# Finishing batch 1's attention inside the first sampling pass of a fused attention and deformable-convolution kernel

## The chip, the cores and the metric

The kernel runs on one core of a Trainium2 chip. The metric is the device time of one launch in microseconds (us). Its engines are TensorE (PE in the profile, its weight loads PEld), VectorE (DVE), ScalarE (ACT), GpSimd (POOL) and SyncE (SP), which here issues transfers. Each runs its own list of instructions in order, and they wait for each other on semaphores.

## The reference, cut to what matters

Two images (batch 0 and 1) of 128 channels and 32x32 pixels go through an attention layer and a block of two deformable convolutions:

```python
h = group_norm(x)
q, k, v = heads(qkv_w @ h + qkv_b)           # 8 heads of 16 channels, 1024 pixels
attn = softmax(q k^T / 4)
x = x + proj_w @ (attn v) + proj_b
residual = x
out = relu(group_norm(deform_conv(x, *offsets1(x), w_dc1)))    # 9 taps, bilinear samples
out = group_norm(deform_conv(out, *offsets2(out), w_dc2))
return relu(out + residual)
```

The offsets of a deformable convolution come from a 3x3 convolution of its own input.

## The kernel before, in words

**Attention.** Batch and heads make 4 groups of 4 heads: groups 0 and 1 are batch 0, groups 2 and 3 batch 1. A group is worked through in two half steps (512 query pixels each), a half step in 8 blocks `kt` of 128 key pixels. In a block TensorE makes 4 score tiles (L1165), ScalarE takes exp of each (L640), and TensorE multiplies the exps of the block before by v (L1176, four matmuls into four column strips). The score tiles go round three PSUM banks, so the fourth score of a block waits for the exp of the first. At the end of a half step ScalarE copies the result out of bank 6 (L633, `take_o`). The row maxima of later half steps are made in between (L1151, L1158, reduced by VectorE at L810); in the last half step, group 3, half 1, there are none left.

**The end of attention**, per batch: the sums of the exps are picked out of the results (`sums`, L1223), VectorE inverts them (`invert`, L851), four matmuls spread the inverse over the rows (`spread_out`, L1231), VectorE multiplies (`normalize`, L855), two halves are projected (`project`, L1237) and added to x (`add_x`, L861). For batch 0 this is done in blocks 1 to 4 of the last half step, for batch 1 after it, each piece between two items of a list named `FIRST` (cuts `POST_CUTS`).

**Sampling.** A deformable convolution is 4 passes `t` (2 layers x 2 batches). TensorE multiplies pixels by tap weights ("y" and "yc" items), VectorE makes the bilinear weights as products of two "tents" (`sample`, L988, L992), and TensorE multiplies both and sums in PSUM banks 0 to 2 (`accumulate`, L1342). A pass has 8 chunks `r`. The tents are made ahead of the pass: the offset convolution ("conv", L1250) is split into bf16 parts by VectorE, TensorE makes sampling points of three tap sets in two axes ("py" and "px", L1282), ScalarE takes the absolute distance to every row or column ("py" L668, 8 instructions; "px" L672, 4, or L674, 1), and VectorE cuts them (`cut_tents`, L969). `sample` of a pass waits for all six tents.

**The ring of items.** Every "y", "yc", "conv", "py", "px", "far", "gn" piece is an item `(kind, t, ...)` of the list `WORK`. TensorE makes the items in order (`make`), each into the next place of a ring of five PSUM banks, and each is emptied by VectorE or ScalarE, which go down the same list (`take`). "py", "px" and the second "y" of a pair belong to ScalarE, all others to VectorE. `FIRST` holds the items ahead of pass 0. Chunk `r` of pass `t` has its own items, made behind that chunk's `accumulate`, and most prepare the next chunks and the next pass.

## Time and profile before

| | us |
|---|---|
| median of 3 runs (490.7 to 492.97) | 491.89 |
| the profiled execution | 487.01 |
| its span in the profile | 485.2 |
| last half step, blocks 0 to 7, to the end of its last exp | 219.0 to 253.5 |
| first `accumulate` of pass 0 begins | 282.83 |
| third `accumulate` of pass 0 begins | 294.56 |

All times of rows are us from the start of the span of that one execution. An f32 matmul shows as two records, so x8 is four matmuls. A matmul's record ends later than the next begins; what one costs is read from start to start.

### The profile page before, as it was taken

The page shows a single profiled execution, that of the slowest core. Times are in us where ns is not written, and L with a number is a line of the kernel's source. Part 1 is how long each engine was busy: PE and PEld are TensorE (multiplying, and loading weights), DVE is VectorE, ACT ScalarE, POOL GpSimd, SP SyncE. Part 2 cuts the span into 40 slices and gives each one's busy share as a digit, 9 for nine tenths or more (in the row PEclk, how much of TensorE's full clock was granted, in tenths as well). Part 3 has the DMA queues.
Part 4 walks back from the last instruction along what each step waited for, and adds up shares of the span by engine and source line. Part 5 has one row for each costly group of instructions (what it writes and reads, how often), then busy time and mean ns, then how long its engine had stood idle before and what let it go on. Part 6 is the DMA issues. An engine that isn't in the chain of part 4 may idle for free.

```text
span 485.2 us, 7840 instructions
## 1 busy us (share of the span) xinstructions
PE 421.3 (87%) x3038; PEld 179.3 (37%) x3038; DVE 339.4 (70%) x477; ACT 232.9 (48%) x460; POOL 58.4 (12%) x114
## 2 busy tenths in 40 slices
PE   0757899998999999998997669989998999998990
PEld 0341012221122222222233255556655664565770
DVE  7677998886988899753346763767775686567723
ACT  1211058876787888786431921391318321840211
POOL 5130050540000000440000500000100000000000
PEclk9975579998999999999999859999999999998996
DMA  4299445770110000002000000000000000000101
GB/s 129 44 253 265 91 94 168 179 235 16 49 18 3 1 3 1 2 5 96 0 1 0 2 0 1 1 1 1 2 1 1 2 1 1 1 1 1 45 1 48
DMA packets 9562, 21.43 MB, mean 44 GB/s; under 512 B 3385, under 2 KB 5113, under 8 KB 8498
## 3 DMA queue, kind: packets, MB, share of 16 engines
q1 hardware_dynamic: 5650, 9.51, 7.7%
q0 software_dynamic: 2256, 7.57, 5.5%
q10 hardware_dynamic: 1616, 3.81, 2.7%
q8 instruction: 26, 0.43, 0.4%
q14 instruction: 14, 0.11, 0.1%
HBM read 13.41 MB, written 7.41 MB: 43 GB/s over the span
## 4 chain that ended last, share of the span: by engine, by line
PE 65%; DVE 18%; ACT 8%; DMA 5%; issue 2%; ACTq 1%; SPq 0%; DVEq 0%
PE ps L1342 15%; PE ps L1265 12%; DVE mx L810 11%; PE ps L1165 10%; PE ps L1176 9%; PE ps L1151 5%; PE ps L1250 4%; ACT arena L668 4%; DMA max_rows<-mxT 2%; PE ps L1273 2%; ACT arena L672 2%; PE ps L1231 2%; DMA arena<-k_rows 2%; DVE acc L851 1%; PE ps L1282 1%
## 5 line engine op out<-in xcount | busy, mean ns | idle before, releaser
L640 ACT ACTIVATE arena<-ps 128x512 f32<-128x512 f32 x256 | 137.8, 598 | 71.0 <-PE ps L1165 70.3
L810 DVE TENSOR_REDUCE mx<-ps 128x1 f32<-128x1024 f32 x128 | 149.7, 1217 | 22.3 <-PE ps L1158 19.3
L1342 PE MATMUL ps<-arena 128*128 128x140 f32 (+9 forms) x576 | 81.0, 296 | 6.7 <-DVE arena L988 6.7
L1165 PE MATMUL ps<-arena 98*128 98x512 bf16 x256 | 79.8, 395 | 5.8 <-ACT arena L640 3.2
L658 ACT COPY arena<-ps 128x512 f32<-128x512 f32 x32 | 18.7, 584 | 122.2 <-PE ps L1265 122.2
L1342 PEld LDWEIGHTS ps<-arena 128*128 128x128 f32 x576 | 70.3, 197 | 13.8 <-DVE arena L988 8.1
L1176 PE MATMUL ps<-arena 128*32 128x512 f32 x512 | 68.1, 604 | 0.1
L1265 PE MATMUL ps<-wdc_sb,flat 128*32 128x256 f32 x1024 | 64.5, 392 | 0.0
L1151 PE MATMUL ps<-arena 64*128 64x512 bf16 x128 | 47.9, 429 | 8.5 <-DVE mx L810 4.9
L1165 PEld LDWEIGHTS ps<-arena 98*128 98x128 bf16 x256 | 16.2, 98 | 80.0 <-ACT arena L640 64.8
L905 DVE COPY arena<-ps 128x512 f32<-128x512 f32 x32 | 22.1, 690 | 27.8 <-PE ps L1265 27.7
L1265 PEld LDWEIGHTS ps<-wdc_sb,flat 128*32 128x32 f32 x1024 | 31.1, 113 | 27.6 <-issue 11.0
L668 ACT ACTIVATE arena<-ps,place 128x256 f32<-128x256 f32 (+3 forms) x96 | 36.8, 531 | 2.6 <-PE ps L1282 2.6
L988 DVE TENSOR_TENSOR arena<-arena 128x560 f32<-128x560 f32 (+1 forms) x64 | 36.2, 608 | 0.4
L1151 PEld LDWEIGHTS ps<-arena 64*128 64x128 bf16 x128 | 11.1, 95 | 56.6 <-DVE mx L810 31.9
L969 DVE TENSOR_SCALAR arena<-arena 128x3040 f32<-128x3040 f32 (+5 forms) x24 | 28.6, 1221 | 2.1 <-ACT arena L668 1.7
L1250 PE MATMUL ps<-cur,woff_sb 128*32 128x512 f32 x144 | 22.1, 597 | 0.0
L1176 PEld LDWEIGHTS ps<-arena 128*32 128x32 f32 x512 | 11.3, 108 | 26.0 <-ACT arena L640 18.1
L1158 PE MATMUL ps<-wdc_sb,cur 64*128 64x512 bf16 x64 | 20.8, 391 | 0.0
L579 POOL COPY flat<-cur 128x256 f32<-128x256 f32 x8 | 3.4, 466 | 118.8 <-ACT cur L689 118.8
L672 ACT ACTIVATE arena<-ps,place 128x352 f32<-128x352 f32 (+3 forms) x32 | 16.0, 606 | 0.0
L876 DVE CAST part<-ps 128x512 bf16<-128x512 f32 x8 | 5.5, 692 | 14.3 <-PE ps L1253 14.3
(139 smaller groups left out, 346.0 us busy)
## 6 DMA issues: line engine op xcount, KB each, us to landing
q_rows<-arena SPq DMA_DIRECT2D x12, 128.0 KB, 4.5
k_rows<-arena ACTq DMA_DIRECT2D x12, 128.0 KB, 5.2
arena<-q_rows SPq DMA_DIRECT2D x2, 768.0 KB, 5.7
arena<-k_rows ACTq DMA_DIRECT2D x2, 768.0 KB, 9.3
q_rows<-arena POOLq DMA_DIRECT2D x12, 128.0 KB, 3.5
arena<-q_rows POOLq DMA_DIRECT2D x2, 768.0 KB, 5.7
k_rows<-arena POOLq DMA_DIRECT2D x12, 128.0 KB, 4.8
arena<-k_rows POOLq DMA_DIRECT2D x2, 768.0 KB, 5.7
```

Source lines behind the costliest of these rows:

```text
L640: nc.scalar.activation(probs[:, u % PBUF, :], ps[:, SCORE_BANKS[(g * 2 * UNITS + u) % len(SCORE_BANKS)], :], ACT.Exp, scale=float(HD) ** - ...
L668: last = nc.scalar.activation(ty_rows(t, g, r), src[:, lo:hi, :], ACT.Abs, bias=neg_ry[:, r:r + 1])
L672: last = nc.scalar.activation(tx_cols(t, g, c), src[:, :, a:z], ACT.Abs, bias=neg_rx[:, c:c + 1])
L810: nc.vector.reduce_max(mx[:, i:i + 1], ps[:, buf:buf + 2, :], AX.XY).then_inc(max_taken, 1)
L969: nc.vector.tensor_scalar(tile, tile, 1.0, 0.0, ALU.subtract, ALU.min).then_inc(tent_ready, 1)
L988: ins = nc.vector.tensor_mul(free_ap(s_start(t, g, r) + skip * span, whole), free_ap(ty0, across), free_ap(tx0 + lo * span, from_tx))
L1151: nc.tensor.matmul(ps[:, buf, :], q_stack[0:64, head_cols(g, j, qt * 128, 128)], k_stack[0:64, head_cols(g, j, 0, HALF)], start=True, stop ...
L1165: nc.tensor.matmul(ps[:, SCORE_BANKS[n % len(SCORE_BANKS)], :], k_stack[0:STACK + 2, head_cols(g, j, kt * 128, 128)], q_stack[0:STACK + 2, ...
L1176: nc.tensor.matmul(ps[32 * j:32 * j + 32, O_BANK, :], v_grp[:, kt, j, :], probs[:, u % PBUF, :], start=(kt == 0), stop=(kt == KT - 1)).the ...
L1250: mm = nc.tensor.matmul(tile, woff_sb[:, layer, k, :], cur[:, b, r:r + SIDE // 2, col:col + SIDE], start=(k < 4), stop=(k in (6, 7, 8)))
L1265: mm = nc.tensor.matmul(ps[32 * j:32 * j + 32, bank, i * 2 * CH:(i + 1) * 2 * CH], pixels, both, start=True, stop=True)
L1342: last = nc.tensor.matmul(image[:, lo - ACC_BASE[k]:hi - ACC_BASE[k], a:z], weights, s, start=False, stop=False)
```

## The change: what it does

The sums, spreads and projections become items of the ring ("sum", "spr", "proj"), with `make` and `take` as for the others. A spread now reads 64 of the 128 rows, those of its own half. A table `BESIDE` says behind which block of the last two half steps an item is made; its key is (half, block). The list `BEHIND` stands between the last half step and pass 0. The items so move:

- batch 0's sums go to block 5 of group 3's first half step, its spreads to blocks (0, 7) and (1, 0), its projections to (1, 1), the two "conv" to (1, 3) and (1, 4), the first pair of "y" and the first "py" to (1, 6), the first "px" to (1, 7);
- the other tents, "yc", the second pair of "y" and batch 1's sums are `BEHIND`;
- batch 1's four spreads are made in chunk 0 of pass 0 and its projections in chunk 1, with the two "far" items (`FIRST_PASS`).

ScalarE takes the items of a block right behind the exps of that block, and waits for `place_ready` (its constants for the tents) ahead of block (1, 4). The tents of pass 0 get a place in memory that is free while group 3 is still worked on; so the stacks of q and k are split into three early groups and one late, which makes one memset and one transfer at the start into two each. From chunk 4 of pass 0 on every item has the bank that it had before.

```diff
-SUMS_BANK = (2, 0)
-SPREAD_BANK = (3, 4, 5, 2, 1, 0, 1, 0)
-PROJ_BANK = (3, 4, 1, 0)
+TAIL_BANKS, END_BANKS = (2, 3, 4, 5), (2, 3, 4, 5, 6, 7)
...
+FIRST_PASS = ([("spr", 1, half, g) for half in range(2) for g in range(2)],
+              [("proj", 1, 0), ("proj", 1, 1), ("far", 0, 0), ("far", 0, 1)], [])
+
+
 def chunk(t, r):
     items = []
+    if t == 0 and r < 3:
+        items += FIRST_PASS[r]
...
-FIRST = [("conv", 0, 0), ("conv", 0, 1), ("y", 0, 0, 0), ("y", 0, 0, 1), ("yc", 0, 0), ("y", 0, 1, 0), ("y", 0, 1, 1),
-         ("far", 0, 0), ("far", 0, 1), ("py", 0, 0), ("px", 0, 0), ("py", 0, 1), ("px", 0, 1), ("py", 0, 2), ("px", 0, 2)]
-IN_STEP = 2
-POST_CUTS = (3, 4, 5, 7, 9, 10, 11)
+BESIDE = {
+    (0, 5): [("sum", 0, 0)],
+    (0, 7): [("spr", 0, 0, 0), ("spr", 0, 0, 1)],
+    (1, 0): [("spr", 0, 1, 0), ("spr", 0, 1, 1)],
+    (1, 1): [("proj", 0, 0), ("proj", 0, 1)],
+    (1, 2): [],
+    (1, 3): [("conv", 0, 0)],
+    (1, 4): [("conv", 0, 1)],
+    (1, 5): [],
+    (1, 6): [("y", 0, 0, 0), ("y", 0, 0, 1), ("py", 0, 0)],
+    (1, 7): [("px", 0, 0)]}
+BEHIND = [("py", 0, 1), ("px", 0, 1), ("y", 0, 1, 0), ("y", 0, 1, 1),
+          ("py", 0, 2), ("px", 0, 2), ("yc", 0, 0), ("sum", 1, 0)]
+FIRST = [item for place in sorted(BESIDE) for item in BESIDE[place]]
 CHUNKS = {(t, r): chunk(t, r) for t in range(PASSES) for r in range(KT)}
 LATE = [("gn", PASSES - 1, 0), ("gn", PASSES - 1, 1)]
-WORK = FIRST + [item for t in range(PASSES) for r in range(KT) for item in CHUNKS[t, r]] + LATE
+WORK = FIRST + BEHIND + [item for t in range(PASSES) for r in range(KT) for item in CHUNKS[t, r]] + LATE
...
-    for item in WORK:
+    bank_of, freed_by, user, at, used = {}, {}, {}, 0, {}
+    for n_item, item in enumerate(WORK):
         wide = 2 if item[0] in ("px", "py") else 1
-        if at + wide > RING:
-            at = 0
-        bank_of[item] = FIRST_BANK + at
+        if n_item < len(FIRST) + len(BEHIND):
+            banks = TAIL_BANKS if n_item < len(FIRST) else END_BANKS
+            places = [bank for bank in banks if wide == 1 or bank % 2 == 0]
+            first = min(places, key=lambda bank: max(used.get(bank + n, -1 if bank < 6 else len(FIRST) - 2)
+                                                     for n in range(wide)))
+        else:
+            if at + wide > RING:
+                at = 0
+            first = FIRST_BANK + at
+            at = (at + wide) % RING
...
+        LATE_AT = 22 * PIX
...
-        ty_at = at[0]
-        carve(2 * TY_WORDS)
-        tx_at = at[0]
-        carve(2 * TX_WORDS)
+        ty_at, tx_at = [0, 0], [0, 0]
+        for n in range(2):
+            ty_at[n] = at[0]
+            carve(TY_WORDS)
+            tx_at[n] = at[0]
+            carve(TX_WORDS)
+            if n == 0:
+                carve(LATE_AT - at[0])
...
-            sp.wait_ge(consts_set, 4)
-            sp.dma_start(k_stack[MAXROW:MAXROW + 2, :].rearrange("s (h n) -> s h n", n=PIX),
-                         ones2[:, :].unsqueeze(1).to_broadcast([2, GROUPS * GROUP, PIX])).then_inc(ones_in, STEP)
+            sp.wait_ge(consts_set, 5)
+            for rows in (early_k, late_k):
+                sp.dma_start(rows[MAXROW:MAXROW + 2, :].rearrange("s (h n) -> s h n", n=PIX),
+                             ones2[:, :].unsqueeze(1).to_broadcast([2, rows.shape[1] // PIX, PIX])).then_inc(ones_in, STEP)
...
-            act.sem_inc(o_taken, 2)
-            for g in range(GROUPS):
-                for u in range(2 * UNITS):
+            def attend(g, places):
+                for u in places:
...
-            act.wait_ge(place_ready, 1)
-            take(FIRST)
+            act.sem_inc(o_taken, 2)
+            for g in range(GROUPS - 1):
+                attend(g, range(2 * UNITS))
+            for n in range(2 * KT):
+                if n == KT + 4:
+                    act.wait_ge(place_ready, 1)
+                attend(GROUPS - 1, range(n * GROUP, (n + 1) * GROUP))
+                take(BESIDE.get((n // KT, n % KT), ()))
+            take_o(2 * GROUPS - 1)
+            take(BEHIND)
...
-            nc.vector.memset(arena[MAXROW:128, ty_at:2 * GROUPS * GROUP * PIX // 2], 0.0).then_inc(consts_set, 1)
+            for start, end in ((ty_at[0], (GROUPS - 1) * GROUP * PIX), (LATE_AT, LATE_AT + GROUP * PIX)):
+                nc.vector.memset(arena[MAXROW:128, start:end], 0.0).then_inc(consts_set, 1)
...
+                    if kind == "sum":
+                                                nc.vector.reciprocal(recip[:, t, :], src).then_inc(work_dve, 1)
+                    elif kind == "spr":
+                        n = 4 * t + 2 * item[3] + item[2]
+                        nc.vector.tensor_mul(o_all[:, n, :], o_all[:, n, :], src).then_inc(work_dve, 1)
+                    elif kind == "proj":
+                        cols = slice((2 * t + item[2]) * HALF, (2 * t + item[2] + 1) * HALF)
+                        nc.vector.scalar_tensor_tensor(out=x1[:, cols], in0=src, scalar=proj_b, in1=x1[:, cols],
+                                                       op0=ALU.add, op1=ALU.add).then_inc(work_dve, 1)
+                        if (t, item[2]) == (0, 1):
+                            dve.wait_ge(border_set, 1)
+                            dve.wait_ge(work_dve, TURN[item])
+                            nc.vector.tensor_copy(interior(0), as_image(x1[:, 0:PIX])).then_inc(cur_ready, 1)
...
+            take(FIRST)
+            cut_tents(("py", 0, 0))
+            cut_tents(("px", 0, 0))
+            cut_tents(("py", 0, 1))
+            take(BEHIND[:3])
+            cut_tents(("px", 0, 1))
+            cut_tents(("py", 0, 2))
+            take(BEHIND[3:7])
+            cut_tents(("px", 0, 2))
             sample(0, 0)
             sample(0, 1)
+            take(BEHIND[7:])
...
+                    if g == GROUPS - 1:
+                        if (half, kt) == (0, 5):
+                            pe.wait_ge(max_taken, 2 * GROUPS * MAXT + 2)
+                            pe.wait_ge(cst_in, STEP)
+                        if (half, kt) == (1, 3):
+                            pe.wait_ge(coefs_ready, 12)
+                            pe.wait_ge(conv_in, STEP)
+                        if (half, kt) == (1, 5):
+                            pe.wait_ge(wdc_in, 2 * STEP)
+                        make(BESIDE.get((half, kt), ()))
...
+                    if bank == O_BANK and item in BEHIND:
+                        pe.wait_ge(o_taken, 2 * GROUPS + 2)
+                    if kind == "sum":
+                        pe.wait_ge(o_taken, 4 * t + 6)
+                        for i in range(4):
+                            mm = nc.tensor.matmul(ps[32 * i:32 * i + 32, bank, :], pick, o_all[:, 4 * t + 2 * (i % 2) + i // 2, :],
+                                                  start=True, stop=True)
+                    elif kind == "spr":
+                        half, g = item[2:]
+                        pe.wait_ge(work_dve, TURN["sum", t, 0])
+                        rows = slice(64 * half, 64 * half + 64)
+                        mm = nc.tensor.matmul(into, spread[rows, 2 * half + g, :], recip[rows, t, :], start=True, stop=True)
+                    elif kind == "proj":
+                        pe.wait_ge(work_dve, TURN["spr", t, item[2], 1])
+                        for g in range(2):
+                            mm = nc.tensor.matmul(into, proj[:, g, :], o_all[:, 4 * t + 2 * g + item[2], :],
+                                                  start=(g == 0), stop=(g == 1))
...
-            step(GROUPS - 1, 1, (), {
-                1: [lambda: pe.wait_ge(max_taken, 2 * GROUPS * MAXT + 2), lambda: sums(0)],
-                2: [lambda n=n: spread_out(n) for n in range(3)],
-                3: [lambda: spread_out(3)],
-                4: [lambda half=half: project(0, half) for half in range(2)],
-                6: [lambda: make(FIRST[:IN_STEP])]})
-
-            second = ([lambda: sums(1)] + [lambda n=n: spread_out(n) for n in range(GROUP, 2 * GROUP)]
-                      + [lambda half=half: project(1, half) for half in range(2)])
-            pe.wait_ge(wdc_in, 2 * STEP)
-            at_item = IN_STEP
-            for cut, post in zip(POST_CUTS, second):
-                make(FIRST[at_item:cut])
-                post()
-                at_item = cut
-            make(FIRST[at_item:])
-            pe.wait_ge(x1_ready, 2 * BATCH)
...
+            step(GROUPS - 1, 0, ((GROUPS - 1, 1),))
+            step(GROUPS - 1, 1, ())
+            make(BEHIND)
             for t in range(PASSES):
```

Three places in the order of the engines. First TensorE, from the last blocks of the last half step to the first matmul of pass 0 (L1165/L1188 scores, L1176/L1199 times v, L1265/L1260 "y", L1223/L1293 sums, L1231 spreads, L1237 projections, L1273/L1268 "yc", L1305 "far", L1282/L1277 "py" and "px"). Before, the end of the tail, behind the first pairs of "y" and batch 1's sums:

```order
L1231 MATMUL ps<-acc,cst_sb 128x512
L1265 MATMUL ps<-wdc_sb,flat 32x256 x16
L1231 MATMUL ps<-acc,cst_sb 128x512
L1305 MATMUL ps<-offs,far_coef 41x512 x2
L1231 MATMUL ps<-acc,cst_sb 128x512
L1282 MATMUL ps<-offs,set_coef 128x512 x2
L1237 MATMUL ps<-arena,prm_sb 128x512 x2
L1282 MATMUL ps<-offs,set_coef 128x512 x2
L1237 MATMUL ps<-arena,prm_sb 128x512 x2
L1282 MATMUL ps<-offs,set_coef 128x512 x4
L1282 MATMUL ps<-offs,coef_sb 128x512 x4
L1320 MATMUL ps<-zeros 128x512
```

The change, from the items of block 6 on:

```order
L1260 MATMUL ps<-wdc_sb,flat 32x256 x16
L1277 MATMUL ps<-offs,set_coef 128x512 x2
L1188 MATMUL ps<-arena 128x512 x4
L1199 MATMUL ps<-arena 32x512 x4
L1277 MATMUL ps<-offs,set_coef 128x512 x2
L1199 MATMUL ps<-arena 32x512 x4
L1277 MATMUL ps<-offs,set_coef 128x512 x4
L1260 MATMUL ps<-wdc_sb,flat 32x256 x16
L1277 MATMUL ps<-offs,coef_sb 128x512 x4
L1268 MATMUL ps<-wdc_sb,flat 128x128 x4
L1293 MATMUL ps<-arena,cst_sb 32x512 x4
L1332 MATMUL ps<-zeros 128x512
```

The first pair of "y" and the first "py" now stand ahead of the last block's scores, the first "px" between the last two products with v, and no spread or projection of batch 1 is left ahead of pass 0. Next ScalarE behind the 23rd exp of the last stretch without a copy (L640/L670 exp, L633/L664 `take_o`, L658/L686 a "y", L668/L696 "py", L672/L700 "px"). Before:

```order
L640 ACTIVATE arena<-ps 128x512 x27
L633 COPY arena<-ps 128x512
L658 COPY arena<-ps 128x512 x2
L668 ACTIVATE arena<-ps,place 128x7x32
L668 ACTIVATE arena<-ps,place 128x10x32 x6
L668 ACTIVATE arena<-ps,place 128x7x32
L672 ACTIVATE arena<-ps,place 128x32x11
```

The change:

```order
L670 ACTIVATE arena<-ps 128x512 x23
L686 COPY arena<-ps 128x512
L696 ACTIVATE arena<-ps,place 128x7x32
L696 ACTIVATE arena<-ps,place 128x10x32 x6
L696 ACTIVATE arena<-ps,place 128x7x32
L670 ACTIVATE arena<-ps 128x512 x4
L700 ACTIVATE arena<-ps,place 128x32x11
L700 ACTIVATE arena<-ps,place 128x448 x2
L700 ACTIVATE arena<-ps,place 128x32x11
L664 COPY arena<-ps 128x512
```

Eight instructions of the first "py" stand ahead of the last four exps, and the first "px" ahead of the last `take_o`. Last TensorE in the change behind the first `accumulate` (L1354) of pass 0, where before the pair of "y" followed it at once, and another pair the second `accumulate`:

```order
L1299 MATMUL ps<-acc,cst_sb 128x512 x4
L1260 MATMUL ps<-wdc_sb,flat 32x256 x16
L1354 MATMUL ps<-arena 128x10x11
L1354 MATMUL ps<-arena 128x10x14 x2
L1354 MATMUL ps<-arena 128x10x11
L1354 MATMUL ps<-arena 128x8x10
L1354 MATMUL ps<-arena 128x8x12 x2
L1354 MATMUL ps<-arena 128x8x10
L1354 MATMUL ps<-arena 128x256
L1303 MATMUL ps<-arena,prm_sb 128x512 x4
L1317 MATMUL ps<-offs,far_coef 41x512 x2
L1260 MATMUL ps<-wdc_sb,flat 32x256 x16
```

Four spreads (L1299) stand behind the first `accumulate`, two projections (four matmuls, L1303) and "far" (L1317) behind the second.

## Rows read from the trace of the kernel before

**Rows 1.** The page: engine totals, and two groups of PSUM copies (busy us, mean ns).
```profile
PE 421.3 (87%) x3038; PEld 179.3 (37%) x3038; DVE 339.4 (70%) x477; ACT 232.9 (48%) x460; POOL 58.4 (12%) x114
...
L658 ACT COPY arena<-ps 128x512 f32<-128x512 f32 x32 | 18.7, 584 | 122.2 <-PE ps L1265 122.2
...
L905 DVE COPY arena<-ps 128x512 f32<-128x512 f32 x32 | 22.1, 690 | 27.8 <-PE ps L1265 27.7
```

**Rows 2.** Chain of waits, batch 0's reciprocal (start us, us, what).
```profile
224.97 3.37 DVE acc L851
```

**Rows 3.** TensorE's order of time, last half step (start, us, line, [idle before, releaser]).
```profile
228.39 2.84 PE L1231 MATMUL ps<-acc,cst_sb 128*128 128x512 f32 x6 [1.08 <-DVE acc L851]
...
236.80 3.70 PE L1237 MATMUL ps<-arena,prm_sb 128*128 128x512 f32 x8
240.34 0.81 PE L1165 MATMUL ps<-arena 98*128 98x512 bf16 x3
241.41 0.39 PE L1165 MATMUL ps<-arena 98*128 98x512 bf16 x1 [0.26 <-ACT arena L640]
...
242.73 0.82 PE L1165 MATMUL ps<-arena 98*128 98x512 bf16 x3
...
251.01 0.82 PE L1165 MATMUL ps<-arena 98*128 98x512 bf16 x3
```

**Rows 4.** The same view, tail and first sampling pass.
```profile
267.05 0.59 PE L1282 MATMUL ps<-offs,set_coef 128*128 128x512 bf16 x2
267.48 1.88 PE L1237 MATMUL ps<-arena,prm_sb 128*128 128x512 f32 x4
...
282.83 4.42 PE L1342 MATMUL ps<-arena 128*128 128x77 f32 x18 [3.70 <-DVE arena L988]
...
290.25 2.52 PE L1342 MATMUL ps<-arena 128*128 128x110 f32 x18
292.69 1.93 PE L1265 MATMUL ps<-wdc_sb,flat 128*32 128x256 f32 x32
294.56 2.52 PE L1342 MATMUL ps<-arena 128*128 128x110 f32 x18
```

**Rows 5.** ScalarE's order of time, one block and the tent chain.
```profile
240.76 2.06 ACT L640 ACTIVATE arena<-ps 128x512 f32<-128x512 f32 x4 [3.86 <-PE ps L1165]
...
267.68 3.30 ACT L668 ACTIVATE arena<-ps,place 128x224 f32<-128x224 f32 x8 [2.47 <-PE ps L1282]
270.81 2.12 ACT L672 ACTIVATE arena<-ps,place 128x352 f32<-128x352 f32 x4
272.74 3.00 ACT L668 ACTIVATE arena<-ps,place 128x192 f32<-128x192 f32 x8
275.47 2.04 ACT L672 ACTIVATE arena<-ps,place 128x320 f32<-128x320 f32 x4
277.22 3.09 ACT L668 ACTIVATE arena<-ps,place 128x192 f32<-128x192 f32 x8
279.95 1.36 ACT L674 ACTIVATE arena<-ps,place 128x1024 f32<-128x1024 f32 x1
```

**Rows 6.** VectorE's order of time, the first samples.
```profile
282.21 0.94 DVE L988 TENSOR_TENSOR arena<-arena 128x392 f32<-128x392 f32 x2
...
284.78 1.21 DVE L988 TENSOR_TENSOR arena<-arena 128x560 f32<-128x560 f32 x2
```

**Rows 7.** Stretches A:B: length, busy us by engine (instructions), granted clock, DMA.
```profile
45.00:50.00 5.00, 4.42 (x9) 0.57 (x10) 5.00 (x5) 0.00 (x0) 0.00 (x0) 0.50 1.04 249
...
112.20:115.60 3.40, 3.40 (x10) 0.56 (x9) 3.20 (x3) 2.90 (x7) 0.00 (x0) 0.50 0.00 0
...
257.40:259.80 2.40, 0.00 (x0) 0.00 (x0) 2.37 (x1) 0.51 (x1) 0.00 (x0) 1.00 0.00 0
...
282.80:289.60 6.80, 6.77 (x42) 5.11 (x46) 3.94 (x9) 0.00 (x0) 0.00 (x0) 0.50 0.00 0
289.70:297.00 7.30, 7.30 (x80) 5.29 (x73) 3.77 (x8) 1.17 (x2) 0.00 (x0) 1.00 0.01 2
```

More of the change, by code:

```diff
@@ L1015, in one_pass @@
                             sample(t + 1, 1)
-            take(FIRST[:IN_STEP])
-            second = ([lambda: invert(1)] + [lambda n=n: normalize(n) for n in range(GROUP, 2 * GROUP)]
-                      + [lambda half=half: add_x(1, half) for half in range(2)])
-            at_item = IN_STEP
-            for cut, post in zip(POST_CUTS, second):
-                take(FIRST[at_item:cut])
-                post()
-                at_item = cut
-            take(FIRST[at_item:])
-            for g in range(3):
-                for kind in ("py", "px"):
-                    cut_tents((kind, 0, g))
+            take(FIRST)
[7 more added lines that the diff above has]
+            cut_tents(("px", 0, 2))
             sample(0, 0)
             sample(0, 1)
+            take(BEHIND[7:])
             for t in range(PASSES):
@@ L1177, in pv_units, with step @@
                                      start=(kt == 0), stop=(kt == KT - 1)).then_inc(probs_used, 1)
-            def step(g, half, nexts, beside={}):
+            def step(g, half, nexts):
                 pe.wait_ge(max_in, (g * 2 + half + 1) * STEP)
```

140 lines of the change are left out of this document (48 added, 92 removed).

## The prediction

> **What bounds the kernel now.** I read the page's totals first, then the chain of waits, then the order of time of each engine from the last half step to the third `accumulate` of pass 0, and last the granted clock by stretch. TensorE is busy for 87% of the span [rows 1], so time is to be had only where it waits. From the third `accumulate` on, both kernels give TensorE the same list in the same order, and from chunk 4 on the same banks, so the question is when the third `accumulate` begins: 294.56 before [rows 4].
>
> Ahead of it TensorE waits in three places. In the last half step it stands idle for 1.08 us while VectorE inverts batch 0's sums, 3.37 us [rows 2, 3]. Behind attention it has little to do while ScalarE makes six tents, from 267.68 to 281.31 (279.95 + 1.36) [rows 5], and the first `accumulate` begins at 282.83 behind VectorE's first sample [rows 4]. And the clock fell there: from 282.80 to 289.60 it was granted at 0.50, the 1.2 GHz level, and the first `accumulate` took 4.42 us [rows 4, 7]. Behind that TensorE is full: 7.30 of 7.30 us [rows 7]. What is moved into pass 0 is therefore paid in full, unless it falls into a wait.
>
> **The change, part by part.** A block of the last half step takes 2.39 us (240.34 to 242.73) [rows 3], TensorE's list setting its length, so an item placed in a block costs its TensorE time. The order of batch 0's sums, spreads, projections and the two "conv" changes, not their sum, and the inversion now has two blocks of cover: sums start in the sixth block of the half step before, the spreads come two blocks (4.8 us) later, more than 3.37. That saves the 1.08. Added are a pair of "y", 1.87 (292.69 to 294.56), and a "py", 0.43 (267.05 to 267.48) [rows 4]. The last block thus begins at 251.01 - 1.08 + 1.87 + 0.43 = 252.23 [rows 3].
>
> *A new wait in the last block.* ScalarE takes the first "py" ahead of the last four exps. TensorE makes it at 251.80; ScalarE starts 0.63 later, as in 267.05 to 267.68, and needs 3.13 to its next work (267.68 to 270.81) [rows 4, 5]. The first of the last exps starts at 255.56. TensorE's fourth score waits for it, 0.65 later (240.76 to 241.41), at 256.21 [rows 3, 5]; its first three are made by about 253.0, so TensorE idles for some 3.2 us. Queued behind that fourth score are both remaining products with v and the first "px". The score and one product take 1.32 (241.41 to 242.73) [rows 3]: "px" at 257.53, ScalarE on it at 258.16.
>
> *The tent chain.* From there ScalarE is never without work: "px" 1.93, `take_o` 0.58, "py" 2.73, "px" 1.75, a "y" copy 0.58, "py" 2.73, each by its distance to the next in the chain of before, or by the mean of a copy [rows 1, 5]. The last "px" begins at 258.16 + 10.30 = 268.46, against 279.95 [rows 5]: 11.5 us earlier. VectorE sampled 2.26 behind that start (282.21) [rows 6]; now a "yc" copy, 0.69 [rows 1], stands between its last two cuts. First sample at 268.46 + 2.26 + 0.69 = 271.41, first `accumulate` 0.62 later at 272.03: 10.8 earlier.
>
> *What comes back.* Behind two samples, 2.57 (282.21 to 284.78), VectorE inverts batch 1's sums, 3.37 [rows 2, 6]. The four spreads behind the first `accumulate` wait for that until 271.41 + 2.57 + 3.37 = 277.35. If the clock is low there the `accumulate` lasts 4.42 and ends at 276.45, so the wait is 0.9; if not it is longer, and the spreads start no sooner. From 277.4, at full clock, TensorE has: four spreads 3.6 (three took 2.68, from 228.39 to the next scores, and show as 2.84), a pair of "y" 1.87, an `accumulate` 2.44 (290.25 to 292.69), both projections 3.54 (236.80 to 240.34), two "far" at the price of a "py", 0.43, a pair of "y" 1.87 [rows 3, 4]. Together 13.75: third `accumulate` at 291.1, against 294.56. **At full clock the change gains 3.45 us.** VectorE is no limit there: its four multiplications, two additions and two "far" are about 0.7 each, beside TensorE's 13.75, and a sample lies two chunks ahead.
>
> *The clock.* The fall to 0.50 cost before whatever ran until 289.6, and that is in the 294.56. In the change TensorE has two idle stretches: the 3.2 us in the last block, and about 4 us ahead of the first `accumulate` (I estimate the end of batch 1's sums near 268). Of stretches alike, 2.4 us without a matmul (257.40 to 259.80) left the clock at 1.00; but from 112.20 to 115.60, at the head of group 1, a full TensorE (3.40 of 3.40 us) ran at 0.50 behind a wait for a transfer [rows 7]. I take both as falls. The first then doubles the 1.32 to the first "px", and the whole tent chain starts 1.3 later; the 3.4 us of the row bound it at 1.7 [rows 7]. The second: before, the clock was back 2.4 us after dense work began (the `accumulate` ended about 287.2, clock back by 289.7) [rows 4, 7]; the spreads are dense too, so half of 2.4, that is 1.2, is lost behind 277.4. Sum: 3.45 - 1.3 - 1.2 = 0.95.
>
> The Trainium skill, "TensorE: Matmul & The Clock Gate", section "HAM oscillation — how this bites in real kernels", speaks against this change: bursts of matmuls parted by waits fall back to the low clock and start each burst cold. By it the sum is this 0.95; with neither fall it is 3.45. The trace agrees in the 0.50 behind the idle stretch that ends at 282.8 [rows 7].
>
> *Free edits.* The second memset and second transfer of ones issue in the first 10 us, with the same words in all; a bound is 0.1 us, since VectorE's first statistics follow the memset. The moved items issue no transfer. ScalarE's wait for constants ahead of the fifth block costs nothing: GpSimd makes them right behind its copy of v for group 3, a whole half step earlier, and only what it came later than that block would hold up exps. GpSimd's copy of batch 1 is released by the second projection near 290, and the "conv" that needs it comes six us or more later.
>
> **Rivals.**
> 1. *The clock stays low through the spreads (slower).* They use 64 rows. From 45 to 50 the maxima, also on 64 rows, kept TensorE busy 4.42 of 5 us and the clock stayed at 0.50 [rows 7]. Then all four spreads take 3.6 more, and the "y" behind them loses 1.2: 3.45 - 1.3 - 4.8 = -2.65, that is 494.5. Against it: those maxima had gaps, and the second and third spread use different rows and may run side by side. It decides against the change once the clock is back later than about 286.
> 2. *No fall in the last block.* Its 3.2 us may pass as the 2.4 did: 3.45 - 1.2 = 2.25, 489.6; with no fall at all, 3.45, 488.4. Two spreads side by side would add up to 0.9.
> 3. *Batch 1's end is hidden in pass 0*, so that all 10.8 us stay: 481.1. The full TensorE behind 289.7 speaks against it [rows 7].
>
> **The numbers.** The profiled execution took 487.01 for a span of 485.2, and the median is 491.89; I take the difference of the one from the other: 491.89 - 0.95 = 490.9. A measurement of this kernel can tell about 0.5%, 2.5 us, from no change. Chances: forecast 0.40, first rival 0.25, second 0.28, third 0.04, else 0.03. Faster needs more than 2.5 us: the third rival, the second with no fall at all or spreads side by side, a few of the forecast: 0.31. Slower: over half of the first rival and the rest: 0.17. Same: 0.52. The range takes in the first two rivals with their bounds (3.45 + 0.9 below, 2.65 and a little above): 487.5 to 494.8.
>
> **What would show it.** A TensorE idle stretch of about 3 us ahead of the last fourth score, released by ScalarE's exp; the first `accumulate` near 272 to 274 in a span counted as before; spreads behind a wait for the reciprocal; and the granted clock in both idle stretches and during the spreads. The forecast is wrong if the tent chain has gaps, if the spreads do not wait, or if VectorE falls behind in chunks 1 and 2.

## The result: faster by 2 to 7 us, where 0.95 was forecast

| | median us | lowest to highest |
|---|---|---|
| before, 5 executions | 490.70 | 486.89 to 492.97 |
| changed, 5 executions | 484.04 | 480.17 to 485.21 |

The ratio is 0.986 (interval 0.982 to 0.991). The range ended at 487.5. The changed kernel was timed twice more: 484.92 beside 490.96 of the kernel before, ratio 0.991 (0.987 to 0.995), and 485.12 beside 488.87, ratio 0.996 (0.991 to 1.000): 6.8, 4.5 and 2.1 us by the three ratios. The executions of one kernel lie up to 10 us apart, and the kernel before against itself gave ratios of 1.006 and 1.010; so one ratio is good to about 1%, and medians and stretches of several profiles are read beside it.

The profiled execution took 480.17 for a span of 478.4, against 487.01 and 485.2. Engine totals of the page of the changed kernel; they answer to [rows 1]:

```profile
PE 417.5 (87%) x3038; PEld 178.0 (37%) x3038; DVE 337.5 (71%) x478; ACT 232.7 (49%) x460; POOL 55.6 (12%) x114
```

TensorE's order of time from the last block to the third `accumulate`, changed kernel (start, us, line, [idle before, releaser]); it answers to [rows 3, 4]:

```profile
250.06 0.81 PE L1188 MATMUL ps<-arena 98*128 98x512 bf16 x3
254.09 0.39 PE L1188 MATMUL ps<-arena 98*128 98x512 bf16 x1 [3.22 <-ACT arena L670]
254.41 1.26 PE L1199 MATMUL ps<-arena 128*32 128x512 f32 x8
255.61 1.03 PE L1277 MATMUL ps<-offs,set_coef 128*128 128x512 bf16 x2
...
270.24 4.43 PE L1354 MATMUL ps<-arena 128*128 128x77 f32 x18 [3.54 <-DVE arena L1013]
275.69 3.74 PE L1299 MATMUL ps<-acc,cst_sb 64*128 64x512 f32 x8 [1.03 <-DVE acc L908]
279.36 1.93 PE L1260 MATMUL ps<-wdc_sb,flat 128*32 128x256 f32 x32
281.23 2.52 PE L1354 MATMUL ps<-arena 128*128 128x110 f32 x18
283.58 3.60 PE L1303 MATMUL ps<-arena,prm_sb 128*128 128x512 f32 x8
...
289.51 2.52 PE L1354 MATMUL ps<-arena 128*128 128x110 f32 x18
```

VectorE's order of time, same kernel; it answers to [rows 6]:

```profile
269.62 0.94 DVE L1013 TENSOR_TENSOR arena<-arena 128x392 f32<-128x392 f32 x2
...
272.20 3.35 DVE L908 RECIPROCAL acc<-ps 128x512 f32<-128x512 f32 x1
```

Stretches of the changed kernel (columns as in [rows 7]; the figure behind POOL's is the granted clock):

```profile
250.90:254.10 3.20, 0.01 (x1) 0.01 (x1) 0.51 (x1) 3.20 (x9) 0.00 (x0) 1.00 0.01 3
254.10:259.90 5.80, 5.60 (x27) 0.90 (x31) 2.33 (x2) 4.62 (x11) 0.00 (x0) 0.71 0.00 0
...
270.20:274.70 4.50, 4.43 (x18) 3.92 (x18) 4.50 (x6) 0.00 (x0) 0.00 (x0) 0.50 0.00 0
275.60:279.40 3.80, 3.71 (x12) 1.94 (x14) 2.08 (x5) 0.00 (x0) 0.00 (x0) 0.55 0.00 0
281.20:289.50 8.30, 8.30 (x64) 4.70 (x60) 5.12 (x10) 0.58 (x1) 1.47 (x3) 1.00 0.01 2
```

Each event of the forecast is there: the fourth score waits 3.22, the first `accumulate` 3.54, the spreads 1.03 for the reciprocal, the clock is low behind both idle stretches, and behind 281.2 TensorE is full. The sum is wrong, and with it the sizes of some of its terms. So the profiles were cut in three: up to block (0, 5), the sixth block of group 3's first half step ("block 5" below: the first behind the last maxima), from it to the third `accumulate`, and behind that. The change works in the middle part. TensorE's order of time where block 5 begins, before and changed:

```profile
211.84 0.82 PE L1165 MATMUL ps<-arena 98*128 98x512 bf16 x3
```

```profile
209.74 0.82 PE L1188 MATMUL ps<-arena 98*128 98x512 bf16 x3
```

All figures of the table are us; "first" and "third" are the first and third `accumulate` of pass 0.

| profile | block 5 begins | to first `accumulate` | first to third | **middle** | behind |
|---|---|---|---|---|---|
| before | 211.84 | 70.99 | 11.73 | **82.72** | 190.64 |
| again_before | 213.70 | 72.61 | 11.98 | **84.59** | 194.21 |
| again2_before | 210.36 | 72.63 | 11.91 | **84.54** | 193.80 |
| changed | 209.74 | 60.50 | 19.27 | **79.77** | 188.89 |
| again_after | 214.75 | 61.36 | 19.94 | **81.30** | 192.55 |
| again2_after | 211.43 | 60.49 | 19.32 | **79.81** | 188.86 |

On the mean the middle is 83.95 before and 80.29 changed, 3.66 less. The first part has the same mean in both, 211.97, and differs by 5 us between profiles of one kernel. Behind the third `accumulate` the means are 192.88 and 190.10, with 3.6 and 3.7 between profiles of one kernel. A ratio leaves out executions more than 1.5% above the fastest of their kernel, a median does not; again_before, again_after and layout_only were profiled in such an execution, and without the first two the middles are 83.63 and 79.79 on the mean, 3.84 apart.

### The profile page after: what moved, and what is told of

The parts are those of the page before. It is cut to its first block, busy times and chain, and to the rows that moved or that the text cites. A ratio compares the mean times of both kernels' runs of the same rounds, so it can differ in the third digit from the quotient of the medians.

```text
span 478.4 us, 7853 instructions
## 1 busy us (share of the span) xinstructions
PE 417.5 (87%) x3038; PEld 178.0 (37%) x3038; DVE 337.5 (71%) x478; ACT 232.7 (49%) x460; POOL 55.6 (12%) x114
## 4 chain that ended last, share of the span: by engine, by line
PE 65%; DVE 19%; ACT 8%; DMA 4%; issue 2%; ACTq 1%; SPq 0%; DVEq 0%
PE ps L1354 14%; DVE mx L847 12%; PE ps L1260 11%; PE ps L1199 10%; PE ps L1188 10%; PE ps L1174 5%; PE ps L1245 4%; ACT arena L696 4%; ACT arena L700 2%; PE ps L1268 2%; PE ps L1299 2%; DMA arena<-k_rows 2%; PE ps L1303 1%; PE ps L1277 1%; DMA arena<-max_rows 1%
## 5 line engine op out<-in xcount | busy, mean ns | idle before, releaser
L670 ACT ACTIVATE arena<-ps 128x512 f32<-128x512 f32 x256 | 137.8, 599 | 67.6 <-PE ps L1188 67.0
L1354 PE MATMUL ps<-arena 128*128 128x140 f32 (+9 forms) x576 | 80.4, 295 | 6.6 <-DVE arena L1013 6.6
L1188 PE MATMUL ps<-arena 98*128 98x512 bf16 x256 | 78.8, 390 | 7.7 <-ACT arena L670 6.4
L686 ACT COPY arena<-ps 128x512 f32<-128x512 f32 x32 | 18.8, 587 | 121.7 <-PE ps L1260 121.7
L1354 PEld LDWEIGHTS ps<-arena 128*128 128x128 f32 x576 | 69.9, 196 | 13.4 <-DVE arena L1013 7.8
L1199 PE MATMUL ps<-arena 128*32 128x512 f32 x512 | 69.1, 613 | 0.1
L1260 PE MATMUL ps<-wdc_sb,flat 128*32 128x256 f32 x1024 | 61.9, 382 | 0.0
L1188 PEld LDWEIGHTS ps<-arena 98*128 98x128 bf16 x256 | 16.0, 98 | 80.2 <-ACT arena L670 65.8
L1260 PEld LDWEIGHTS ps<-wdc_sb,flat 128*32 128x32 f32 x1024 | 30.1, 110 | 26.3 <-issue 9.5
L696 ACT ACTIVATE arena<-ps,place 128x256 f32<-128x256 f32 (+3 forms) x96 | 36.7, 516 | 0.2 <-PE ps L1277 0.2
L994 DVE TENSOR_SCALAR arena<-arena 128x3040 f32<-128x3040 f32 (+5 forms) x24 | 27.6, 1172 | 12.1 <-ACT arena L696 8.5
L1199 PEld LDWEIGHTS ps<-arena 128*32 128x32 f32 x512 | 11.0, 108 | 25.9 <-ACT arena L670 17.8
L700 ACT ACTIVATE arena<-ps,place 128x352 f32<-128x352 f32 (+3 forms) x32 | 15.9, 588 | 1.2 <-PE ps L1277 1.2
```

What stands on the lines that cost most here:

```text
L670: nc.scalar.activation(probs[:, u % PBUF, :], ps[:, SCORE_BANKS[(g * 2 * UNITS + u) % len(SCORE_BANKS)], :], ACT.Exp, scale=float(HD) ** - ...
L696: last = nc.scalar.activation(ty_rows(t, g, r), src[:, lo:hi, :], ACT.Abs, bias=neg_ry[:, r:r + 1])
L700: last = nc.scalar.activation(tx_cols(t, g, c), src[:, :, a:z], ACT.Abs, bias=neg_rx[:, c:c + 1])
L994: nc.vector.tensor_scalar(tile, tile, 1.0, 0.0, ALU.subtract, ALU.min).then_inc(tent_ready, 1)
L1188: nc.tensor.matmul(ps[:, SCORE_BANKS[n % len(SCORE_BANKS)], :], k_stack[g][0:STACK + 2, head_cols(j, kt * 128, 128)], q_stack[g][0:STACK + ...
L1199: nc.tensor.matmul(ps[32 * j:32 * j + 32, O_BANK, :], v_grp[:, kt, j, :], probs[:, u % PBUF, :], start=(kt == 0), stop=(kt == KT - 1)).the ...
```

## The experiments

**1. The same two kernels again, and the layout alone.** again_after, again_before: no edit. layout_only: the order of before with the changed memory layout.

```
+ LATE_AT = 22 * PIX
+ early_q, early_k (3 groups) | v_all | parts | late_q, late_k (1 group) | v_grp ...
+ two memsets, two transfers of the ones
```

> The changed kernel once more, for a second profile. The first profile put 3.0 us of the gain between block (0, 5) of the last half step and the third accumulate of the first pass, 2.1 us ahead of that block and 1.75 us behind the third accumulate. Theory 1 (the whole gain is local, and the first profile of the kernel before was a quick one): ratio 0.986, and start to third accumulate shorter than in a second profile of the kernel before by 5 us or more, with block (0, 5) at the same time in both. Theory 2 (the layout quickens the first 210 us): block (0, 5) begins at about 209.7 again, and near 211.8 in the kernel before. Theory 3 (clock falls and transfer waits differ from execution to execution, and the true gain is about 3 us): block (0, 5) and the stretch behind the third accumulate differ by 1 us or more between the two profiles of the same kernel, and the ratio moves towards 0.992.

> The kernel before once more, for a second profile and as a measure of the timing. All theories: ratio 1.000 within 0.004. Theory 1: profile near 490 us, the extra 3 us against the first profile standing between block (0, 5) and the third accumulate. Theory 2: block (0, 5) begins at 211.8 again. Theory 3: block (0, 5) begins up to 2 us away from 211.8, and the falls of the clock at 112 and 440 us stand elsewhere or are missing.

> The order of the kernel before with the memory layout of the changed one alone: the last group's stacks in a place of their own, two memsets, two transfers of the ones, the tents of one pass apart. Forecast in the prediction: nothing. Theories 1 and 3: ratio 1.000 within 0.004, block (0, 5) at about 211.8 as before. Theory 2: ratio 0.996, block (0, 5) near 209.7, the wait for the maxima's rows near 110 us at 1.2 us rather than 2.4 us.

Measured: 484.92; 492.43 (ratio 1.006, 1.001 to 1.011); 490.11 (1.001, 0.996 to 1.006). Theory 2 falls: layout_only begins block 5 at 215.70, waits 2.58 for the maxima's rows near 113, and has 83.72 in the middle. The layout is free within that interval, as forecast. Much of what looked like gain outside the middle comes and goes from execution to execution. TensorE's order of time at the start of the fourth pass, changed kernel and then again_after, the same program:

```profile
433.21 2.38 PE L1354 MATMUL ps<-arena 128*128 128x77 f32 x18 [1.37 <-DVE arena L1013]
```

```profile
439.75 4.24 PE L1354 MATMUL ps<-arena 128*128 128x77 f32 x18 [1.37 <-DVE arena L1013]
```

The idle time is 1.37 in both, and the `accumulate` behind it once runs at the full clock and once at half.

**2. A third profile of each.** No edit.

> The kernel before, third profile. Theory (a fall of the clock behind the last block in most executions): 84 to 84.6 us from block (0, 5) to the third accumulate, the granted clock below 1.00 in the 10 us behind the wait for batch 1's reciprocal. Rival (the first profile was the typical one): 82.7, clock 1.00 there. Ratio 1.000 within 0.004.

> The changed kernel, third profile: 79.8 to 81.3 us for the same stretch, a fall behind the idle 3.22 us or none; ratio 0.986 to 0.991, about 4 us of gain between the two profiles in that stretch if the theory holds, 2 us if the first profile of the kernel before was typical.

Measured: 492.16 (1.010, 1.005 to 1.015) and 485.12 (0.996). The theory holds in the profiles: the 3.22 and a fall in the changed kernel, 79.81, and in the kernel before a fall that the first profile did not have. TensorE's order of time and a stretch of again2_before, behind the wait for batch 1's reciprocal:

```profile
258.34 1.12 PE L1231 MATMUL ps<-acc,cst_sb 128*128 128x512 f32 x2 [2.62 <-DVE acc L851]
259.30 1.74 PE L1273 MATMUL ps<-wdc_sb,flat 128*128 128x128 f32 x8
260.83 1.91 PE L1231 MATMUL ps<-acc,cst_sb 128*128 128x512 f32 x2
```

```profile
258.30:263.00 4.70, 4.66 (x16) 2.55 (x20) 1.60 (x3) 0.00 (x0) 0.00 (x0) 0.64 0.00 0
```

and the stretch of the first profile of before, behind the same wait:

```profile
259.80:264.50 4.70, 4.68 (x45) 2.52 (x45) 2.76 (x4) 0.00 (x0) 0.00 (x0) 1.00 0.00 0
```

The same program, the same wait; in 4.7 us 16 matmul records at a clock of 0.64, or 45 at 1.00. It costs 1.6 us up to the first `accumulate` (72.61 and 72.63 against 70.99), most of the 1.8 to 1.9 between the middles; the other 0.2 lies in the pair of "y" behind that `accumulate`. layout_only and before_fill (6), which have the old order too, fell behind the same wait, with 72.47 and 72.60: four profiles of five.

**3. The first part of the change undone** (b1_ahead): batch 1's spreads and projections behind its sums, ahead of pass 0.

```
- FIRST_PASS = ([spr 1 x4], [proj 1 x2, far x2], [])
- BEHIND = [..., sum 1]
+ FIRST_PASS = ([], [far x2], [])
+ BEHIND = [..., sum 1, spr 1 x4, proj 1 x2]
```

> The changed kernel with its first part undone: all four spreads and both projections of batch 1 ahead of the first accumulate, behind the reciprocal. First accumulate at 73.5 us from block (0, 5) (reciprocal's end 65.8, spreads 2.5 to 3.7, a multiplication 0.7, projections 3.6), third accumulate 6.9 to 8.8 us behind it: 81 to 82.3, 1 to 2 us later than in the changed kernel (80.3) and 2 to 3 us earlier than in the kernel before (84.3). Ratio 0.994. If moving batch 1 into the pass gives nothing (TensorE full there): 80.3, as the changed kernel.

Measured: 492.84 beside 490.99, ratio 0.997 (0.989 to 1.004); middle 83.49, of that 74.46 to the first `accumulate`. This is more than expected, and the middle lies 0.5 below the mean of before. TensorE's order of time:

```profile
277.28 3.83 PE L1299 MATMUL ps<-acc,cst_sb 64*128 64x512 f32 x8 [9.32 <-DVE acc L908]
281.86 3.67 PE L1303 MATMUL ps<-arena,prm_sb 128*128 128x512 f32 x8 [0.75 <-DVE arena L911]
285.47 0.38 PE L1332 MATMUL ps<-zeros 1*128 1x512 bf16 x1
285.78 2.38 PE L1354 MATMUL ps<-arena 128*128 128x77 f32 x18
```

TensorE stands idle for 9.32 behind the sums, since VectorE inverts them only behind two samples, from 273.78 to 277.13. In the changed kernel the first `accumulate` lies in that time. With the reciprocal so late, having the tents earlier is worth almost nothing if batch 1's end stands ahead of the first `accumulate`; early_sum (8) shows what an earlier reciprocal makes of it.

**4. The spreads over 128 rows again** (spr128).

```
- rows = slice(64 * half, 64 * half + 64)
+ rows = slice(0, 128)
```

> The changed kernel with each spread over all 128 rows again, as in the kernel before, where the changed one uses the 64 rows that count. Theory (a spread on rows 0 to 63 and one on rows 64 to 127 run side by side, which the prediction left out of its forecast): the four spreads of the first chunk take 5 us rather than 3.74 to 4.0, the third accumulate comes 1.0 to 1.3 us later; the pairs in the last half step, which share their rows, stay at 0.96 each. Rival (nothing runs side by side, the clock alone made them short): the same time.

Measured: 487.93 beside 490.99, ratio 1.001 (0.997 to 1.005). TensorE's order of time and the stretch of the spreads:

```profile
276.00 6.08 PE L1299 MATMUL ps<-acc,cst_sb 128*128 128x512 f32 x8 [1.08 <-DVE acc L908]
```

```profile
276.00:282.10 6.10, 6.10 (x12) 2.44 (x16) 3.31 (x6) 0.00 (x0) 0.00 (x0) 0.60 0.00 0
```

6.08 at a clock of 0.60, where the changed kernel shows 3.74 at 0.55: not the clock. First to third `accumulate` takes 21.62, against 19.51 on the mean: 2.1 longer, nearly twice what was expected. In the last half step a pair that shares its rows gains nothing by having 64 of them: 1.91 from start to start in the changed kernel, 1.82 with 128 rows in spr128. TensorE's order of time, changed kernel and then spr128:

```profile
217.79 1.98 PE L1299 MATMUL ps<-acc,cst_sb 64*128 64x512 f32 x4
219.70 0.82 PE L1188 MATMUL ps<-arena 98*128 98x512 bf16 x3
```

```profile
218.95 1.98 PE L1299 MATMUL ps<-acc,cst_sb 128*128 128x512 f32 x4
220.77 0.81 PE L1188 MATMUL ps<-arena 98*128 98x512 bf16 x3
```

So it is not the smaller number of rows: spreads on rows 0 to 63 and on rows 64 to 127 run side by side. The Trainium skill, "TensorEngine Tiling (Array Packing)", section "Theoretical Speedup", gives up to twice the rate where only 64 rows are contracted. At full clock four take 2.41, as early_sum (8) shows:

```profile
272.40 2.48 PE L1299 MATMUL ps<-acc,cst_sb 64*128 64x512 f32 x8
274.81 0.38 PE L1332 MATMUL ps<-zeros 1*128 1x512 bf16 x1
```

At the price of three in [rows 3], 2.68, four would take 3.57, so this order (two on the low rows, then two on the high) gets 1.5 times. The 1.16 saved are more than the 0.89 of one spread; how the four overlap in detail is not shown.

**5. The idle stretches filled.** before_gap and after_gaps: matmuls on constants, their result overwritten, where TensorE waits.

```
+ for _ in range(11):   # before_gap: ahead of the wait for batch 1's reciprocal
+     nc.tensor.matmul(ps[:, SPREAD_BANK[n], :], coef_sb[:, 0:128], coef_sb[:, 0:HALF], start=True, stop=True)
+ # after_gaps: 14 ahead of the last fourth score, 15 ahead of the first accumulate
```

> The kernel before, with 11 matmuls put into TensorE's 2.62 us idle behind the last block, where it waits for batch 1's reciprocal; their result is overwritten. Theory (in most executions of the kernel before the clock falls there, in the profile that the prediction read it did not): no fall in the profile between that wait and the first accumulate's idle gap, 82.7 us from block (0, 5) to the third accumulate as in that first profile and not 83.7 to 84.6 as in the three others; median 1.2 to 1.6 us below the kernel before, ratio 0.997. Rival (the longer stretch has another cause): still 84.3, ratio 1.000.

> The changed kernel, with 14 matmuls in its idle 3.22 us ahead of the last fourth score and 15 in its idle 3.54 us ahead of the first accumulate; their results are overwritten. Prediction's step (two falls cost 1.3 and 1.2): clock at 1.00 through both, the first accumulate takes 2.4 us in place of 4.42, the spreads still start behind the reciprocal; 77.8 from block (0, 5) to the third accumulate against 80.3 on the mean of three profiles. If the falls cost less than the prediction charged: 78.8 to 79.5. If the clock falls in spite of the matmuls: 80.3.

Measured: before_gap 487.59 beside 490.99, ratio 0.999 (0.995 to 1.002): the median fell by 3.4, the ratio hardly, so no gain in time is shown. Its one profile has no fall behind the last block, 71.01 to the first `accumulate`, and a middle of 82.16. That speaks for the theory against the rival's 84.3, but no more than that: one profile of five had no fall there without the matmuls, and 0.6 of the 82.16 comes from a shorter pair of "y" behind the first `accumulate`. after_gaps: 486.24, ratio 0.994 (0.990 to 0.997), middle 79.22. TensorE's order of time, after_gaps:

```profile
255.49 3.19 PE L1190 MATMUL ps<-coef_sb 128*128 128x512 bf16 x14
258.88 0.39 PE L1193 MATMUL ps<-arena 98*128 98x512 bf16 x1 [0.20 <-ACT arena L670]
...
274.38 2.38 PE L1359 MATMUL ps<-arena 128*128 128x77 f32 x18 [0.20 <-DVE arena L1013]
279.83 3.20 PE L1304 MATMUL ps<-acc,cst_sb 64*128 64x512 f32 x8 [3.07 <-DVE acc L908]
```

The clock stays up through both, yet only 1.1 us of the expected 2.5 comes back: the shorter `accumulate` turns into a longer wait for the reciprocal, 3.07 in place of 1.03, and the clock falls in that (0.67 over the spreads). Filling a gap moved it.

**6. The idle places elsewhere filled** (before_fill, after_fill).

```
+ # step(0, 0), ahead of the wait for the maxima's rows: 8 matmuls
+ # one_pass(t > 0), ahead of zero_matmul(0, True): 5 matmuls
```

> The kernel before, with TensorE kept busy in the idle places outside the changed stretch at which the clock fell in some profiles and not in others: 8 matmuls ahead of the first wait for the maxima's rows (idle 1.2 to 2.7 us near 110), and 5 ahead of the first accumulate of each later pass (idle 0.8 and 1.4 us near 387 and 438). Nothing else is changed and their results are overwritten. Theory 3 (falls outside the stretch come by chance): no fall at 110 to 120 and 438 to 450 in the profile, the times lie closer together (in the kernel before from 484.7 to 494.5), median about 487, ratio 0.992. If those falls cost nothing: ratio 1.000. If the added matmuls only lengthen the path: ratio 1.003.

> The changed kernel with the same added matmuls at the same places. Theory 3 with a local gain of 3.1 us (the mean of three profiles of the order before, 83.7 us from block (0, 5) to the third accumulate, less that of two of the changed one, 80.5): median 3.1 us below that of before_fill, about 484, ratio 0.985. Theory 4 (the change also makes falls outside its stretch rarer, and these are the other 1.5 to 2 us of the timed gain): the falls once prevented in both, the difference to before_fill is 3.1 us, while the two kernels without the added matmuls stand 4.5 to 5 us apart. If the timed difference stays at 5 us: the gain is in the local stretch and the profiles undersize it.

Measured: 492.39 beside 491.11, ratio 1.004 (1.001 to 1.007); 487.07, ratio 0.993 (0.990 to 0.996). The first 8 stood in the wrong place: at 64.19, 3.6 us of the path at half clock, not near 110, where the fall stayed. Both kernels carry that. The other 5 worked: no fall behind 430, 190.00 and 189.69 behind the third `accumulate`, and the times lie within 3.6 and 3.4 us. The two still differ by 5.3; their two profiles differ by 5.6, 4.55 of it in the middle (84.51 and 79.96), 0.74 ahead, 0.31 behind. Theory 4 expected 3.1 here; it was the last branch of the expectation that came, so rarer falls behind the pass are not what the gain needs.

**7. The first tents behind the last exponentials** (py_later).

```
- (1, 6): [y, y, ("py", 0, 0)], (1, 7): [("px", 0, 0)]
+ (1, 6): [y, y], (1, 7): [("py", 0, 0), ("px", 0, 0)]
```

> The changed kernel with the first direction of tents taken behind the last four exponentials rather than ahead of them (ScalarE's first of three sets moves from the seventh to the eighth block). Prediction's step: the fourth score of the last block waits 3.22 us for it. Expected by it: that wait is gone, no fall of the clock in the last block, the second direction begins on ScalarE 1.2 us earlier since its idle 1.18 us is gone, the first accumulate 1.0 to 1.2 us earlier, counted from block (0, 5); the wait for the reciprocal stays; ratio to the kernel before 0.988, 1 us below the changed kernel. Rival: the chain of tents sets the end in any case, and the first accumulate moves by less than 0.3 us.

Measured: 486.92, ratio 0.994 (0.991 to 0.997); to the first `accumulate` 59.81 against 60.78 on the mean, middle 79.41. The 0.97 is there, but no time under the changed kernel's, and the expectation of no fall missed: the idle time went to the next points, and the clock fell behind them (0.57 from 260.0 to 264.0). TensorE's order of time:

```profile
252.30 0.39 PE L1188 MATMUL ps<-arena 98*128 98x512 bf16 x1 [0.46 <-ACT arena L670]
...
257.61 0.60 PE L1277 MATMUL ps<-offs,set_coef 128*128 128x512 bf16 x2 [1.96 <-ACT arena L696]
260.03 1.01 PE L1277 MATMUL ps<-offs,set_coef 128*128 128x512 bf16 x2 [1.81 <-ACT arena L664]
```

**8. A better version** (early_sum; es_py adds the edit of 7; es_py_tail the 5 matmuls of 6; es_py_all 8 matmuls ahead of each of two waits in `BEHIND`).

```
- FIRST_PASS = ([spr 1 x4], [proj 1 x2, far x2], [])
- BEHIND = [py 1, px 1, y, y, py 2, px 2, yc, sum 1]
+ FIRST_PASS = ([proj 1 x2], [far x2], [])
+ BEHIND = [py 1, sum 1, px 1, y, y, py 2, px 2, yc, spr 1 x4]
  # VectorE: reciprocal ahead of the third cut, the four multiplications behind the first sample
```

> The changed kernel with batch 1's sums put behind the second direction of tents, its reciprocal between two cuts, and its four spreads put into TensorE's idle 3.5 us ahead of the first accumulate; the projections go into the first chunk. All theories of the local stretch: the first accumulate stays at 270.2 (plus or minus 0.5), the wait for the reciprocal (1.03 us) is gone, 3.7 us of spreads leave the path, and with no idle gap the first accumulate runs at the full clock (2.5 in place of 4.4 us): the third accumulate 5.5 us earlier than in the changed kernel, ratio 0.975. If the clock falls all the same (the first accumulate at 4.4 us): third accumulate 3.7 us earlier, ratio 0.979. If the cuts are held up by the reciprocal: the first accumulate up to 3 us later, ratio 0.986.

> Both: batch 1's sums early with its spreads in the idle gap ahead of the first accumulate (as early_sum, 74.1 us from block (0, 5) to the third accumulate against 79.8 and 81.3 in the changed kernel) and the first tents behind the last four exponentials (as py_later). Expected if the two add up: 73 us for that stretch, ratio 0.980, faster than early_sum by about 1 us. If the reciprocal between the cuts is what sets the chain in early_sum: 74 us, no faster than early_sum.

> es_py (batch 1's sums and spreads ahead of the first accumulate, first tents behind the last exponentials) with 5 matmuls ahead of the first accumulate of each later pass. If the falls behind 430 cost as the profiles show (tail 192.2 to 192.6 with a fall, 189.7 and 190.0 with the matmuls): 1.5 to 2 us below es_py, ratio 0.970. If the matmuls cost what they save: 0.974.

> es_py_tail with 8 matmuls in each of the two idle stretches of 1.97 and 1.91 us that stand in es_py behind the last block. If the clock then stays at 1.00 from the last block to the third accumulate: the points, sums and the pair of y there are short again, up to 1 us less than es_py_tail (ratio 0.968) as far as ScalarE's tents do not set the chain; if they do, the same time as es_py_tail.

| kernel | median us | before beside it | ratio | middle |
|---|---|---|---|---|
| early_sum | 481.84 | 490.96 | 0.985 (0.976 to 0.993) | 74.14 |
| es_py | 478.49 | 491.11 | 0.974 (0.970 to 0.979) | 73.08 |
| es_py_tail | 476.13 | 488.87 | 0.978 (0.974 to 0.982) | 73.06 |
| es_py_all | 475.65 | 488.87 | 0.976 (0.973 to 0.980) | 72.62 |

All beat the kernel before, es_py by over 2% with its whole interval; by the medians es_py_all is 13 us below before and 9.5 below the changed one (485.12 beside it). early_sum's lead over the changed kernel stands in its middle, 6.15 us; the intervals of their ratios overlap. Its first `accumulate` came 1.2 later than the 60.50 expected, 61.68, the reciprocal now standing between VectorE's cuts. es_py came as expected (73.08 for 73); es_py_tail and es_py_all did not reach the ratios of 0.970 and 0.968. Order of time of TensorE in es_py_all, and its stretch up to the third `accumulate`:

```profile
268.10 2.50 PE L1302 MATMUL ps<-acc,cst_sb 64*128 64x512 f32 x8
270.53 0.39 PE L1335 MATMUL ps<-zeros 1*128 1x512 bf16 x1
271.53 2.38 PE L1357 MATMUL ps<-arena 128*128 128x77 f32 x18 [0.61 <-DVE arena L1012]
273.75 3.60 PE L1306 MATMUL ps<-arena,prm_sb 128*128 128x512 f32 x8
```

```profile
255.30:284.00 28.70, 25.48 (x199) 12.85 (x192) 24.01 (x32) 14.49 (x35) 3.45 (x5) 1.00 0.01 1
```

The spreads stand in what was the second idle gap, nothing waits for the reciprocal, and the clock is 1.00 throughout. es_py_tail's 189.68 behind the third `accumulate`, against 192.19 in es_py, is the fall at the fourth pass gone. What es_py_all adds is 0.44 in its middle and not to be told in its time.

## Why the prediction was wrong, step by step

- **Stall, last block, free edits: right.** No wait for batch 0's reciprocal; a wait of 3.22 where 3.2 was forecast; the layout costs nothing. Counted from block 5 as in the first profile, the last block begins at 252.16 (forecast 252.23).
- **The tent chain: right in order, 0.3 to 0.5 too long.** At full clock the forecast put the first `accumulate` 60.19 behind block 5. With no fall behind the last block it came at 59.64 (spr128) and 59.85 (after_gaps).
- **The wait for the reciprocal: right**, 1.03 in three profiles, forecast 0.9.
- **The two falls: the changed kernel's side was right in size.** The first costs 0.9 to 1.7 (60.49 to 61.36, against 59.64), forecast 1.3. It set in late in the first profile, where the way from the fourth score to "px" is 1.52 (1.31 in spr128, which has no fall there); in again_after that way took 2.40, near the doubled 1.32 of the forecast. The second makes the spreads 3.67 to 3.93 from start to start where full clock gives 2.41; forecast 1.2, measured about 1.4.
- **The step that failed first: "four spreads 3.6" in "What comes back".** At full clock they take 2.41, since halves of the rows run side by side. The forecast priced them one after the other, and had "side by side" only as a remark in the second rival, at up to 0.9; it is 1.2 at full clock and 2.1 where the clock is low.
- **The step that failed second: the "Sum" of "The clock", 3.45 - 1.3 - 1.2 = 0.95.** It charged falls to the changed kernel and set them against one profile of before which happened to have none behind its last block. The 257.40 to 259.80 at 1.00 [rows 7] was read as a property of that stretch; in two of three profiles of the same kernel the clock fell behind it, with 1.8 to 1.9 us more in the middle (1.6 of it up to the first `accumulate`), and the one profile with the gap filled has none. This is the largest of the terms below. The median beside it, 491.89 against 487.01 of the profiled execution, could have warned of it.
- **Added up**, in us of the middle: forecast 0.95; first `accumulate` 0.71 earlier than 60.19 + 1.3; first to third 0.76 shorter than forecast (20.27; 19.51); before 1.23 longer on its mean: 3.65, against 3.66 measured.
- **Rivals.** The first (a low clock through the spreads) came for the spreads, 0.55 over them, but side by side they took 3.67 where it feared 7.2; the "y" behind them lost nothing in the first profile (1.87). The second was the nearest, with its remark 487.5, still 3.5 too slow. The third was no more than partly so: 11.3 us earlier at the first `accumulate` on the mean (72.08 and 60.78), 7.6 of it given back by the third.

By the Trainium skill, "TensorE: Matmul & The Clock Gate", section "HAM oscillation — how this bites in real kernels", bursts parted by waits start cold. The falls in the changed kernel agree (0.71 and 0.50 above). Behind the 2.62 us of the kernel before it came so in again2_before (0.64) and not in the first profile (1.00); the prediction set no such fall against the kernel before.

**Open:** the profiles place 3.7 to 4.55 in the middle, the medians give 3.8 to 6.7, the ratios 2.1 to 6.8. The rest may be the 2.8 behind the third `accumulate` that three profiles of each show. In the 8 us from the first `accumulate` of the fourth pass the clock was at 0.79, 0.57 and 0.57 in the three of before, and at 1.00, 0.57 and 1.00 in the three of the changed kernel; whether the change makes that fall rarer or it came so by chance is not shown. With the matmuls of 6 in both, 0.31 of it was left, and the difference in time was not smaller.

## What to carry to other kernels

Before a fall of the clock is charged to a change, read the same place in several profiles of the kernel before: one profile shows one outcome of several. Work that must come back onto a full engine was cheapest here in the idle stretch that the change itself opens (the spreads ahead of the first `accumulate`: 6.15 us of the middle on top of the change's 3.66, from 80.29 to 74.14 with the wait for the reciprocal gone). Before filling an idle stretch with matmuls that do no work, look for a wait for another engine behind it: in after_gaps the gap moved there.

## What was not expected of the hardware

- f32 matmuls on rows 0 to 63 and on rows 64 to 127 run side by side: 2.41 us for four, where 128 rows cost 0.89 each; 3.74 against 6.08 at a clock of 0.55 and 0.60.
- Equal idle stretches of the same program end with the clock up or down from one execution to the next: 1.37 us at the fourth pass (1.00 in the first profile of the changed kernel, 0.57 in again_after, over the next 8 us), 2.62 behind the last block (1.00 and 0.64).
- Five matmuls ahead of the wait of 1.37 us: the clock was at 1.00 behind it in all four profiles that had them (before_fill, after_fill, es_py_tail, es_py_all), and between 0.57 and 0.79 over the next 8 us in 11 of the 14 without them.
